# The output projection of two batches, in half-tile pieces inside the attention loop of a transformer block

### Which function is being tuned?

```python
mod = silu(c) @ W_mod + b_mod
sh_msa, sc_msa, g_msa, sh_mlp, sc_mlp, g_mlp = split(mod, 6)
x = x + g_msa * _attention(_modulate(_layernorm(x), sh_msa, sc_msa), W_qkv, W_out, b_out)
x = x + g_mlp * _ff(_modulate(_layernorm(x), sh_mlp, sc_mlp), W1, b1, W2, b2)
# _attention: softmax(q k^T / 8) v per head, then out @ W_out + b_out
# _ff: gelu(x @ W1 + b1) @ W2 + b2
```

### What does the change do?

The output projection of batches 0 and 1 moves into steps 16 to 31 of the loop. Each step makes half of one 128-row tile (12 matmuls) in `ps_proj`, between the k and the q projection; ScalarE reads it out, and at every second step GpSimd adds the bias and the two halves. Batches 2 and 3 keep the former way, at other places. Their bias, and that of the MLP, is multiplied by the gate and added to the residual rows by GpSimd, and the bias matmuls are gone. The MLP's second product makes two tiles at a time, f by f, each f as soon as its hidden slice is ready. The gates of batch 0 get a tile of their own that is loaded at step 3, its residual rows are loaded one step earlier. The later weights are split at other steps, and the hardware loops are written out. VectorE's residual and statistics of the next batch are spread between the low halves of the hidden slices. Not shown in the diff: `cond` is loaded ahead of `x`; the gate products, the second modulation columns and two Newton steps move back a little in steps 0 and 1; the store of the gates is issued within step 0.

```diff
-        WREST = {6: 0, 7: 1, 8: 2, 9: 3, 13: 4, 14: 5, 15: 6, 16: 7, 17: 8, 18: 9, 19: 10, 20: 11}
+        WREST = {5: 0, 6: 1, 11: 2, 13: 3, 16: 4, 17: 5, 18: 6, 19: 7, 20: 8, 21: 9, 22: 10, 23: 11}
 
         def ln_part(j):
 
             b, c = LN_PARTS[j]
             return DC * (b - 1) + c
 
+        EARLY_FIRST = NP // 2
+        EARLY_BATCHES = 2
...
+        def early_chunk(j):
+
+            n = j - EARLY_FIRST
+            return n if 0 <= n < 2 * QT * EARLY_BATCHES else None
+
         def over_pairs(eng, pair):
-            for j in range(FIRST):
+            for j in range(NP + 3):
                 pair(j, j % BODY)
-            with eng.Fori(FIRST // BODY, (NP - 2) // BODY) as i:
-                for k in range(BODY):
-                    pair(BODY * i + k, k)
-            for j in range(NP - 2, NP + 3):
-                pair(j, j % BODY)
...
-                    if p == NP - 1 and qt == 1:
-                        sp.wait_ge(v_made, NP)
+                    if p == 0 and qt == 1:
+
+                        sp.wait_ge(gates_read, 1)
+                        sp.dma_start(gate_store, gate_rows.rearrange("b g d -> b (g d)")).then_inc(gates_stored, 16)
+                    if p == NP - 2 and qt == 2:
+
+                        sp.wait_ge(q_made, NP)
                         sp.dma_start(x_res[:, 0, :, :], x_tiles[:, 0, :, :]).then_inc(xr_loaded[0], 16)
...
+                if p == 3:
+                    sp.dma_start(gates_first[:, :, :].rearrange("p g d -> p (g d)"),
+                                 gate_store[0:1, :].to_broadcast([P, 2 * D])).then_inc(gates_loaded[0], 16)
...
+            def add_early(n):
+
+                b, tile = n // (2 * QT), n // 2 % QT
+                pool.wait_ge(early_read, n + 1)
+                if n == 1:
+                    pool.wait_ge(bias_loaded, 16 * 2)
+                nc.gpsimd.tensor_tensor(attn_part, attn_part, bias_bc[:, 0, :], ALU.add).then_inc(early_biased, 1)
+                pool.wait_ge(early_biased, n // 2 + 1)
+                nc.gpsimd.tensor_tensor(attn_early[b][:, tile, :], attn_early[b][:, tile, :], attn_part,
+                                        ALU.add).then_inc(early_ready, 1)
...
+            def add_attn_bias(b):
+
+                row = gate_bias[:, 0, :]
+                nc.gpsimd.tensor_tensor(row, gates[:, b, 0, :], bias_bc[:, 0, :], ALU.mult).then_inc(gate_bias_ready, 1)
+                step[1] += 1
+                pool.wait_ge(gate_bias_ready, step[1])
+                for t in range(QT):
+                    nc.gpsimd.tensor_tensor(x_res[:, b, t, :], x_res[:, b, t, :], row, ALU.add).then_inc(attn_bias_ready, 1)
+
+            def add_mlp_bias(b):
+
+                row = gate_bias[:, 1, :]
+                if b > 0:
+                    pool.wait_ge(mlp_bias_ready, QT * b)
+                gate = gates_first[:, 1, :] if b == 0 else gates[:, b, 1, :]
+                nc.gpsimd.tensor_tensor(row, gate, bias_bc[:, 1, :], ALU.mult).then_inc(gate_bias_ready, 1)
+                step[1] += 1
+                pool.wait_ge(gate_bias_ready, step[1])
+                for t in range(QT):
+                    nc.gpsimd.tensor_tensor(x_res[:, b, t, :], x_res[:, b, t, :], row, ALU.add).then_inc(mlp_bias_ready, 1)
...
+            pool.wait_ge(xn2_ready, 1)
+            add_mlp_bias(0)
+            pool.wait_ge(xr_loaded[1], 16)
+            pool.wait_ge(gates_loaded[1], 16 * (B - 1))
+            add_attn_bias(2)
+            pool.wait_ge(attn_bias_ready, QT)
+            add_attn_bias(3)
+            for b in range(1, B):
+                pool.wait_ge(xn2_ready, b + 1)
+                add_mlp_bias(b)
...
+            def read_early(n):
+
+                b, tile = n // (2 * QT), n // 2 % QT
+                act.wait_ge(early_made, n + 1)
+                if n % 2 == 1 and n > 1:
+                    act.wait_ge(early_ready, n // 2)
+                nc.scalar.activation(attn_early[b][:, tile, :] if n % 2 == 0 else attn_part, ps_proj[:, 0:D], ACT.Copy,
+                                     scale=1 / WS).then_inc(early_read, 1)
...
                     exps(j, m, 1)
+                    if early_chunk(j) is not None:
+                        read_early(early_chunk(j))
                     exps(j, m, 2)
...
+            def residual_gate(b, half):
+
+                if b < EARLY_BATCHES:
+                    dve.wait_ge(early_ready, QT * b + 2 * half + 2)
+                    made = attn_early[b][:, 2 * half:2 * half + 2, :]
+                else:
+                    dve.wait_ge(attn_made, 2 * (b - EARLY_BATCHES) + half + 1)
+                    made = ps_attn[:, half, :, :]
+                if b > 1:
+                    dve.wait_ge(y_ready, 2 * b + half - 3)
+                nc.vector.tensor_tensor(scaled[:, half, :, :], made, gate_row(b, 0), ALU.mult).then_inc(attn_read, 1)
+
+            def residual_add(b, half):
+
                 dve.wait_ge(attn_read, 2 * b + half + 1)
+                if b >= EARLY_BATCHES:
+                    dve.wait_ge(attn_bias_ready, QT * (b - EARLY_BATCHES) + 2 * half + 2)
                 rows = x_res[:, b, 2 * half:2 * half + 2, :]
-                link(nc.vector.scalar_tensor_tensor(out=rows, in0=scaled[:, half, :, :], scalar=1 / WS, in1=rows,
-                                                    op0=ALU.mult, op1=ALU.add), base)
-
-                nc.vector.memset(wait_bearer[:, :], 0.0)
-                for t in (2 * half, 2 * half + 1):
-                    ins = nc.vector.bn_stats(stats[:, t, :], x_res[:, b, t, :])
-                return ins
-
-            def layernorm(b, stats_made, before):
-
-                base = LINKS * b
-                link(stats_made, base)
-                nc.vector.memset(wait_bearer[:, :], 0.0)
+                link(nc.vector.scalar_tensor_tensor(out=rows, in0=scaled[:, half, :, :],
+                                                    scalar=1.0 if b < EARLY_BATCHES else 1 / WS, in1=rows,
+                                                    op0=ALU.mult, op1=ALU.add))
+
+            def residual_stats(b, t):
+                return nc.vector.bn_stats(stats[:, t, :], x_res[:, b, t, :])
+
+            def residual(b, half):
+                residual_gate(b, half)
+                residual_add(b, half)
+                residual_stats(b, 2 * half)
+                return residual_stats(b, 2 * half + 1)
...
                 for f in range(FC):
                     dve.wait_ge(h_hi_ready, FC * b + f + 1)
                     nc.vector.tensor_tensor(h_lo[:, f, :], gelu_out[:, f % 2, :], h_hi[:, f, :],
                                             ALU.subtract).then_inc(h_lo_ready, 1)
+                    if not last:
+                        if f == 1:
+                            residual_gate(b + 1, 1)
+                        if f == 2:
+                            residual_add(b + 1, 1)
+                        if f == 3:
+                            residual_stats(b + 1, 2)
+                        if f == 4:
+                            stats_made = residual_stats(b + 1, 3)
+                            link(stats_made)
                 if not last:
-                    layernorm(b + 1, residual(b + 1, 1, True), True)
+                    layernorm(b + 1, None)
...
+                if early_chunk(j) is not None:
+                    pe.wait_ge(*((k_copied, j + 1) if exists(j, ahead=1) else (v_copied, j)))
+                    early_out(early_chunk(j))
...
+                    elif early_chunk(j) is not None:
+                        pe.wait_ge(early_read, early_chunk(j) + 1)
...
-                    for tile in range(3):
-                        attn_out(0, tile)
-                if isinstance(j, int) and j == NP + 1:
-                    attn_out(0, 3)
+                if j == NP:
+                    attn_out(2, 0)
+                    attn_out(2, 1)
+
+            def early_out(n):
+
+                b, tile = n // (2 * QT), n // 2 % QT
+                if n == 0:
+                    pe.wait_ge(wrest_ready, 4)
+                if n % (2 * QT) == 0:
+                    pe.wait_ge(o_lo_ready, PAIRS * (b + 1))
+                tok = slice(tile * P, (tile + 1) * P)
+                for i in range(PAIRS // 2):
+                    h = PAIRS // 2 * (n % 2) + i
+                    ins = split_product(ps_proj[:, 0:D], o_hi[:, b, h, tok], o_lo[:, b, h, tok], wout_hi[:, h, :],
+                                        wout_lo[:, h, :], i == 0, i == PAIRS // 2 - 1)
+                ins.then_inc(early_made, 1)
...
-                nc.tensor.matmul(o, ones[:, :], bias_rows[:, 0, :], start=True, stop=False)
                 for h in range(PAIRS):
-                    ins = split_product(o, o_hi[:, b, h, tok], o_lo[:, b, h, tok], wout_hi[:, h, :], wout_lo[:, h, :],
-                                        False, h == PAIRS - 1)
+                    ins = split_product(ps_attn[:, half, t, :], o_hi[:, b, h, tok], o_lo[:, b, h, tok], wout_hi[:, h, :],
```

(113 more changed lines are left out.)

48 lines of the change are left out of this document (16 added, 32 removed).

### What does the profiler show before the change?

The page is one execution under the profiler, slowest core; times in us unless marked ns, Lnnn a source line. Parts: engine busy times, 40 slices in busy tenths (PEclk is TensorE's granted clock), DMA queues, the critical chain, the costliest instruction groups (busy, mean ns, idle before and its releaser), DMA issues.

```text
span 569.1 us, 10726 instructions
## 1 busy us (share of the span) xinstructions
PE 489.0 (86%) x3407; PEld 249.1 (44%) x3407; DVE 460.5 (81%) x834; ACT 422.5 (74%) x929; POOL 304.9 (54%) x342
## 2 busy tenths in 40 slices
PE   5678888878698998888888888888679899999987
PEld 4233333333233343333333333333248577695836
DVE  5889999999989999999999999999933574455551
ACT  3478999988689999999999999999940543517170
POOL 1669898684867899987975747547441000000000
PEclk9987999998889999999999999999979999999999
DMA  8998999997869999999999999899996001010001
GB/s 249 377 162 177 185 178 156 189 177 147 150 98 192 177 169 174 177 181 161 180 189 181 181 179 177 171 179 175 177 213 194 1 1 39 1 37 0 20 19 38
DMA packets 285252, 82.93 MB, mean 146 GB/s; under 512 B 273412, under 2 KB 283156, under 8 KB 285208
## 3 DMA queue, kind: packets, MB, share of 16 engines
q1 hardware_dynamic: 285208, 82.38, 75.3%
HBM read 13.13 MB, written 2.11 MB: 27 GB/s over the span
## 4 chain that ended last, share of the span: by engine, by line
DVE 34%; PE 31%; issue 15%; ACT 9%; POOL 5%; DMA 3%; SPq 1%; DVEq 0%; ACTq 0%; POOLq 0%
DVE gates L836 20%; DVE neg_max L822 7%; ACT r L574 5%; PE ps_scores L973 4%; PE ps_scores L972 4%; PE ps_scores L974 4%; PE ps_scores L1087 4%; PE ps_vals L1045 3%; ACT ps_scores L564 2%; DMA r<-gates 2%; PE ps_proj L972 2%; PE ps_proj L973 2%; POOL r L463 2%; PE ps_proj L974 2%; DVE r L806 1%
## 5 line engine op out<-in xcount | busy, mean ns | idle before, releaser
L564 ACT ACTIVATE ps_scores<-ps_scores,neg_max 128x512 f32<-128x512 f32 x256 | 171.8, 681 | 13.8 <-DVE neg_max L822 13.6
L836 DVE SCALAR_TENSOR_TENSOR gates<-ps_scores,recip,r 128x512 f16<-128x512 f32 x256 | 176.7, 742 | 5.6 <-ACT r L574 5.4
L574 ACT ACTIVATE r<-ps_scores,recip 128x512 f16<-128x512 f32 x256 | 159.7, 705 | 22.6 <-DVE recip L828 22.2
L1087 PE MATMUL ps_scores<-r 64*128 64x512 f16 x768 | 106.7, 386 | 60.9 <-DVE gates L836 52.8
L822 DVE TENSOR_REDUCE neg_max<-ps_scores 128x2 f32<-128x1024 f32 x128 | 152.4, 1211 | 6.7 <-PE ps_scores L1087 6.5
L1045 PE MATMUL ps_vals<-r,v_hi 128*64 128x512 f16 x512 | 92.9, 403 | 3.2 <-ACT r L583 3.1
L1087 PEld LDWEIGHTS ps_scores<-r 64*128 64x128 f16 x768 | 28.5, 95 | 130.1 <-DVE gates L836 100.7
L435 POOL TENSOR_TENSOR r<-r 128x512 f16<-128x512 f32 x62 | 71.6, 1156 | 5.0
L433 POOL CAST r<-r 128x512 f16<-128x512 f32 x62 | 37.8, 610 | 40.6 <-DVE r L811 32.5
L564 ACT ACTIVATION_READ_ACCUMULATOR ps_scores<-ps_scores,neg_max 128x1 f32 x256 | 58.4, 228 | 0.0
L1045 PEld LDWEIGHTS ps_vals<-r,v_hi 128*64 128x64 f16 x512 | 30.1, 113 | 49.7 <-issue 24.4
(11 more groups left out here) (141 smaller groups left out, 901.2 us busy)
## 6 DMA issues: line engine op xcount, KB each, us to landing
r<-in_L_cond_W_qkv_dram SPq DMA_DIRECT2D x2, 1152.0 KB, 8.2
r<-in_x_dram SPq DMA_DIRECT2D x4, 512.0 KB, 4.6
r<-in_L_cond_W_dram SPq DMA_DIRECT2D x2, 1024.0 KB, 13.1
r<-r SPq DMA_TRANSPOSE x128, 3.4
r<-gates SPq DMA_TRANSPOSE x128, 3.4
out_dram<-wqkv SPq DMA_DIRECT2D x8, 256.0 KB, 2.2
wqkv<-in_x_dram SPq DMA_DIRECT2D x1, 1536.0 KB, 9.7
r<-in_L_cond_W_mod_dram SPq DMA_DIRECT2D x1, 1024.0 KB, 6.7
```

What stands on the lines that cost most here:

```text
L564: e = nc.scalar.activation(made[:, h, :], made[:, h, :], ACT.Exp, bias=neg_max[:, qt, h:h + 1], accum_out=sums[:, m % 2, qt, h:h + 1])
L574: ins = nc.scalar.activation(probs_hi[:, qt, h, :], ps_scores[slot(m, qt)][:, h, :], ACT.Copy, scale=recip[:, qt, h:h + 1])
L836: ins = nc.vector.scalar_tensor_tensor(out=probs_lo[:, qt, h, :], in0=ps_scores[slot(m, qt)][:, h, :], scalar=recip[:, qt, h:h + 1], in1=p ...
L1087: ins = nc.tensor.matmul(ps_scores[slot(m, qt)][:, h, :], q[rows, u, qt * P:(qt + 1) * P], k[rows, u, :], start=(i == 0), stop=(i == 2))
```

### How long did it take before?

| | before |
|---|---|
| time, median of 3 runs | 570.43 us (568.23 to 571.23) |
| the profiled execution | 570.9 us, span 569.1 us |
| TensorE matmul busy | 489.0 us, 86% |
| VectorE busy | 460.5 us, 81% |
| ScalarE busy | 422.5 us, 74% |
| GpSimd busy | 304.9 us, 54% |
| mean granted TensorE clock | 0.972 |

### Faster or slower?

New time over old: 0.9742, so faster.

The kernel after the change took 553.47 us (median of 4 runs, 551.22 to 558.32); the kernel before, run beside it, 569.33 us (567.18 to 571.23). The ratio is 0.9742, 95% interval 0.9701 to 0.9783. The profiled execution of after took 554.47 us with a span of 552.5 us, against a span of 569.1 us before: 16.6 us less.

What follows compares the result with a forecast made beforehand. VectorE (96%) and ScalarE (94 to 95%) were taken to bound the loop, TensorE alone the stage after. From 570.4 us, 24 us off and 9 us added gave 555.4 us; predicted 555 us, range 545 to 565 us.

Steps and rivals of the forecast that it cites:

- the stage after the loop: From the loop's end to the kernel's end: earlier layernorm, less TensorE work and fewer waits, together 23 us less.
- An earlier second layernorm: At the loop's end: with early gates and projection, batch 0's residual and layernorm start right behind the last softmax, 11 us.
- Less TensorE work and fewer waits after that: First hidden slice to end: nine output tiles become five (10.5 us), 16 bias matmuls go (1.7 us), plus wait terms.
- the last batch's wait: Last batch, TensorE busy 2.83 of 5 us: MLP product no longer waits for all hidden slices, about 2 us less.
- 2 given back: After the loop: new waits for the next layernorm cost perhaps 2 us.
- The cost in the loop: 16 steps: 12 more matmuls (1.3 us) and a ScalarE read-out (0.4 us) each; 0.55 us a step, 9 us in all.
- the reckoning by free time: Loop steps of about 11.8 us: TensorE has some 1.5 us and ScalarE 0.6 us free for the added work.
- the q projection's place behind the piece: In the loop steps: the added piece sits between k and q in one PSUM bank; no separate size given.
- The start: At the kernel's start: the earlier condition vector may save 1 us.
- the room on GpSimd where the weights went: In the loop: GpSimd, 58% busy, had room where the later weights now go; no time given.
- The strongest way to the other side: Loop: read-out and longer one-bank chain stall VectorE 1.6 us in each of 16 steps, 26 us, about 573 us; slower 0.05.

### Why was the prediction right, and where its terms were wrong?

The prediction said 555 us (545 to 565) and faster with a chance of 0.91; the time was 553.5 us, at a ratio of 0.974. The main cause of the gain is the stage after the loop: from the end of the last softmax to the end of the span it took 124.5 us, against 150.1 us before, 25.6 us less.

- **An earlier second layernorm, forecast 11 us: measured 12.1 us.** Before, VectorE stood idle for 11.94 us behind the last softmax, waiting for batch 0's gates; after, it starts at once. With the gates loaded late and all else as after, the kernel took 563.6 us, 10 us more. But the gates were only half of it: giving them their own early tile in the kernel before changed nothing (567.4 us beside 567.3 us), because VectorE then waited 9.36 and 5.97 us for the projection. The two parts gave 1.2 and 2.9 us alone, 12.1 us together. The prediction had asked for both, and that reasoning held.
- **Less TensorE work and fewer waits after that, forecast 12.2 us net (10.5 for four output tiles, 1.7 for 16 bias matmuls, 2 for the last batch's wait, 2 given back): measured 13.5 us.** From the first hidden slice to the end it took 107.2 us instead of 120.7 us. TensorE is full in nearly all of that stretch, so work taken off it counts one for one. The sum left out a term: the nine output tiles had a bias matmul each, which went too, 1.0 us at 0.11 us each. The shares of the single terms weren't tried.
- **The cost in the loop, forecast 0.55 us a step, 9 us: measured 14.7 us, 0.92 us a step.** This is the term that was mis-sized. The step that failed is the reckoning by free time: TensorE had 1.5 us and ScalarE 0.6 us free in a step, so 1.3 us and 0.4 us of new work seemed nearly to fit. Free time was not what counted. The forecast did name the q projection's place behind the piece (a step's 12 matmuls of the moved projection) in one PSUM bank, but gave it no price. Reading out and adding only 8 of 256 columns took the read-out from 0.40 to 0.19 us and each addition from 0.72 to 0.20 us, and left all steps as they were (12.3 and 13.1 us in turn, 553.7 us), so this load on ScalarE and GpSimd costs nothing. A quarter of the matmuls alone brought the steps only to 12.6 us. A quarter of the matmuls with the read-out ahead of ScalarE's second exponentials brought them to 11.6 and 12.1 us, the level of before, and the kernel to 541.4 us. The cost is two chains of nearly the same length: piece, values and q projection on TensorE (with GpSimd's splits of v, k and q behind the values at every second step), and the read-out's turn on ScalarE. Whoever shortens the first meets the other 0.1 us later; the read-out moved ahead with full pieces wasn't run.
- **The start, forecast 1 us: measured 5.7 us up to step 16.** Missed was what the other placing of the weight splitting does. The prediction spoke only of the room on GpSimd where the weights went, not of what they had disturbed where they were. It also took that room from the wrong stretch: its 58% busy is of 300 to 400 us, while most of the weights now split after step 16 fall before 300 us, where GpSimd was 87% busy. That cost nothing: with the former steps put back, the steps from 16 on took the same 12.3 and 13.1 us. The whole kernel then took 559.0 us, 5.5 us more than with the new ones, a size on which noise bears (554.1 to 560.7 us against 551.2 to 558.3 us). The steps show it more firmly: steps 8 to 15 together took 101.9 to 104.3 us in the three profiled kernels with the former placing and 98.5 to 100.7 us in the five with the new one. In steps 7 to 10 VectorE's work on the later batches' statistics ran beside GpSimd's splitting, and the granted TensorE clock dipped to a mean of 0.88 and 0.89 in steps 8 and 9, where it stays at 1.00 after the change. Of 4.6 us in these steps, 1.4 us are longer small VectorE instructions and 3.2 us VectorE's waits for the q projection. Those waits go with the clock. Between 100 and 215 us, in all eight profiled kernels, VectorE waited for that projection once for each stretch at half clock, 0.7 to 2.2 us within it or within 2 us behind it, and at no other time; the kernel that had no such stretch there had no such wait.

So the sum came out within 2 us partly by luck: the loop cost 5.7 us more than forecast, the steps ahead of it gave 4.7 us more, and the stage after it 2.6 us more (25.6 against 23). What was right by reasoning is the direction and the stage after the loop. The strongest way to the other side, 1.6 us lost in each step, was the right mechanism at nearly twice its size.

Open: the cause of the clock dips. With the former placing of the weights the clock fell to 1.2 GHz at 127.1 us and at 140.7 to 140.8 us in all three executions recorded with it, and at 154.4 us in two of them. With the new placing it fell once, between 150.3 and 152.0 us, in four of five executions, and not at all in the fifth. So the dips follow the placing in the profiled executions. One execution with the former placing, without a profile, had a mean granted clock of 0.993 and took 554.1 us; one with the new placing at the same mean took 551.2 us. By this one pair, some 3 us of the gain are there without a difference in the mean clock. From 120 to 127 us, ahead of the first dip, TensorE was busy for 4.69 of 7 us before and for 5.15 of 7 us after, where no dip came. That the longer VectorE instructions left TensorE idle and so brought the dips is an inference; no run took them away by themselves. Nor was it tried what writing out the loops, the order of loads at the start, or each part of the second MLP product is worth.

### What carries over to other kernels?

When work is put into a loop whose engines are nearly full, don't price it by each engine's free time. Find the order that the shared buffer forces, here k, copy, piece, read-out, q, copy, v, and look for every consumer that has its turn in it; then shorten all near-equal chains together or expect little. A wait for a load is worth removing only with the wait that would end next: look at when each other input is ready. And background work on GpSimd is best kept out of the steps in which VectorE runs its small instructions.

### What did the runs show of the hardware?

Small VectorE instructions on 128x8 elements took 0.16 to 0.17 us by themselves and up to 1.02 us beside GpSimd's wide tensor instructions. Timelines of the kernel before, VectorE first, then GpSimd:

```profile
149.93 0.99 DVE L721 TENSOR_TENSOR newton<-rstd 128x8 f32<-128x8 f32 x1
150.95 0.96 DVE L722 SCALAR_TENSOR_TENSOR newton<-newton,var 128x8 f32<-128x8 f32 x1
151.95 0.17 DVE L723 SCALAR_TENSOR_TENSOR rstd<-newton,rstd 128x8 f32<-128x8 f32 x1
152.15 0.46 DVE L721 TENSOR_TENSOR newton<-rstd 128x8 f32<-128x8 f32 x1
```

```profile
149.74 1.15 POOL L475 TENSOR_TENSOR r<-r 128x512 f16<-128x512 f32 x1
150.85 1.04 POOL L402 TENSOR_TENSOR r<-r,w_scale 128x512 f32<-128x512 f32 x1
151.96 0.64 POOL L406 CAST wout_hi<-r 128x512 f16<-128x512 f32 x1
```

The first ends with GpSimd's subtraction and the second with its multiplication. The third started 0.01 us ahead of GpSimd's cast and took its 0.17 us; the fourth started within the cast and ended with it, after 0.46 us. The Trainium skill (GPSIMD Engine Reference, Specifications) says that GpSimd's SBUF interfaces are shared with VectorE and that there is contention with VectorE instructions of two SBUF inputs or in a two-port mode. The trace agrees for these; the low halves, with one input in PSUM, kept their 0.74 us each throughout.

TensorE's clock cost time in a loop that TensorE doesn't bound, because VectorE waits for the q projection in its chain: 1.06 us at 131.1 us of the kernel before, where the clock had been at half from 127.1 to 130.6 us. A dip seen from close, by stretches of the kernel after with the weights split at their former steps:

```profile
126.00:130.00 4.00, 4.00 (x21) 1.32 (x19) 4.00 (x7) 3.95 (x11) 2.64 (x3) 0.64 1.00 190
...
141.00:144.00 3.00, 3.00 (x15) 1.05 (x14) 3.00 (x4) 3.00 (x9) 0.09 (x1) 0.50 1.18 114
144.00:153.00 9.00, 7.85 (x54) 3.29 (x52) 7.81 (x16) 6.44 (x14) 8.54 (x11) 0.99 0.75 150
```

In the second stretch the granted clock is half, and TensorE gets through 5 matmuls a us; in the third it is full and gets through 6 a us with an eighth of the time idle. The Trainium skill (TensorE: Matmul & The Clock Gate, What's actually happening) names two states, 1.2 and 2.4 GHz; the trace agrees, as the records of every profiled execution here hold only the full and the half clock.
